# Rope attention: first scores on two pairs of PSUM banks in turn, two value projections among them, and one query projection ahead of the output's wait

## The chip, the cores and the metric

The kernel runs on one core of a Trainium2 chip. The metric is the device time of the whole program in microseconds (us), the median of several executions; smaller is better. PE is the matrix engine (TensorE), PEld its weight load, DVE the vector engine, ACT the scalar engine, POOL GpSimd and SP the engine that issues the transfers.

## What is computed

The reference passes 8 sequences of 512 tokens, 512 wide, through four blocks: a delta-rule attention, a ternary feed-forward block, a rope attention and an FP4 feed-forward block. Each has a layer norm in front, another behind, and a residual. Only the third block is touched here. Cut to what matters:

```
B, S = (2, 512)                                   # run here on 8 sequences
xn = rms_norm(x, rms_w)
q = (xn @ wq + bq).reshape(B, S, NUM_HEADS, HEAD_DIM)      # 16 heads of 32
k = (xn @ wk + bk).reshape(B, S, NUM_HEADS, HEAD_DIM)
v = (xn @ wv + bv).reshape(B, S, NUM_HEADS, HEAD_DIM)
q = apply_rope(q)
k = apply_rope(k)
scores = jnp.einsum('bshd,bthd->bhst', q, k) / jnp.sqrt(jnp.asarray(HEAD_DIM, dtype=x.dtype))
scores = jnp.where(causal, scores, -jnp.inf)
probs = jax.nn.softmax(scores, axis=-1)
out = jnp.einsum('bhst,bthd->bshd', probs, v).reshape(B, S, KEY_DIM)
return out @ wo + bo + residual
```

## The kernel before, in words

The block `rope_attention` (L1806) makes one trip for each of the 8 sequences. Each engine has its own program, written out in order; semaphores (`wait`, L1866) tie the programs together. A trip has these stages on PE (`trip`, L2012).

**Projections.** `project(i, n)` (L1926) is 12 matmuls of 128x512 in fp16: four chunks, each with high and low parts (`three`, L1911). n = 0 to 3 are the keys of the four token tiles, 4 to 7 the queries, 8 to 11 the values. They go to a ring of three PSUM banks, `t_ps`. DVE evacuates keys and queries with `evacuate` (L2182) and turns them with `rotate` and `low`; POOL does half of the products (L2128); ACT cuts the high parts (`high`, L2083). The value tiles are evacuated by `evacuate_v` (L2202). Four key projections of the next sequence stand at the end of a trip, among the normalisation of this one's output. The trip itself begins with six projections (four queries, two values).

**Turn.** `turn_stacks` (L1936) waits for all low parts, then makes 16 groups of four 128x128 transposes, k and q for each of 8 head pairs, k into the banks `s_ps[0]` and `at_ps` in turn, q into `s_ps[1]` and `tp`. ACT copies each k group to `kT` (L2092), DVE each q group to `qT` (L2265). The last two value projections stand behind groups 2 and 5 (`V_TURN`).

**First scores.** For the first two head pairs (`PAIR_LEAD`), `scores` (L1950) writes the masked scores of one unit (a head pair and a token tile of 128 queries against 128 to 512 keys) into the two banks `s_ps`, one for each head. DVE takes the row maxima with two reductions (`maxima`, L2207). The next unit waits for both, as this wait says:

```
if step(j, t, 0) >= 2:
    wait(pe, ev["mx_ready"], i, step(j, t, 1) - 1)
```

After four units DVE writes the shifts (`shifts`, L2212) that a transpose and an ACT copy bring into qT.

**Main loop.** For each of the 8 pairs (L2025) PE makes the scores of the pair two ahead, the shifted scores of this pair (`shifted`, L1971), which ACT puts through the exponential, and the weighing of the pair before it (`weigh`, L1988), which sums the weighted values in `at_ps` and the denominators in `den_ps`. In DVE's queue the maxima stand among steps of the norms (`between`, L2276).

**End.** DVE takes the reciprocal of the denominators (L2287), PE spreads it (`spread`, L2004), DVE normalises and cuts the low part (`cut_low`, L2224). PE waits for the last cut (`at_lo_cut`, L2054) and makes the output projection, 48 matmuls into four banks (`s_ps`, `at_ps`, `den_ps`). DVE adds the output (`add_output`, L2243); PE waits for these adds (`y_out`) ahead of the next turn.

The change touches `turn_stacks`, `scores`, `weigh` and `trip` on PE, and `maxima`, `tiles` (L2229) and `trip` (L2255) on DVE. No transfer by DMA is in any of them.

Of the kernel before, what the change touches and what calls it, by code (L numbers as in the profile page):

```python
# [21 lines left out]
AX = mybir.AxisListType.X  # L22

P = 128
D = 512
SEQS, T = 8, 512
TT = T // P
# [1739 lines left out]
QUADS = HEADS // 4  # L1767
WEDGE = [0, 512, 896, 1152]
PACKED = 1280
V_FIRST, V_TURN = 2, (2, 5)  # L1770
POST_ROOT = 7
PAIR_LEAD = 2
RING = 3
# [32 lines left out]
def rope_attention(nc, x_sb, consts, a, rope_w, seqs=SEQS):  # L1806
# [3 lines left out]
    with ExitStack() as ctx:  # L1810
# [32 lines left out]
        kT, qT = s.sb("kT", [P, SC, T], F16), s.sb("qT", [P, SC, T], F16)  # L1843
# [9 lines left out]
        ln.banks = [s_ps[0], s_ps[1], tp]  # L1853
        turn_ps = (s_ps[0], at_ps), (s_ps[1], tp)
        y_ps = s_ps + [at_ps, den_ps]
        post = LayerNormPost(s, x_sb, half, tmp=res)
        NKQ = 2 * TT
        STEPS = PAIRS * TT * 2
# [7 lines left out]
        def wait(eng, event, i, k=None):  # L1866
            eng.wait_ge(event.sem, event.upto(i, k))

        def rows(e):
            return slice(e * STACK, (e + 1) * STACK)  # L1870

        def step(j, k, e):

            return (j * TT + k) * 2 + e
# [35 lines left out]
        def _(pe):  # L1910
# [15 lines left out]
            def project(i, n):  # L1926

                before = n - RING
                if before >= NKQ:
                    wait(pe, ev["v_ready"], i, before - NKQ + 1)  # L1930
                elif before >= 0:
                    wait(pe, ev["qb_ready"], i, before + 1)
                mm = three(t_ps[n % RING][:, :], tok_parts(ln.hi, ln.lo, n % TT), col_parts(w_hi, w_lo, (D, 0, 2 * D)[n // TT]))
                mm.then_inc((ev["proj_done"] if n < NKQ else ev["v_done"]).sem, 1)

            def turn_stacks(i):  # L1936

                wait(pe, ev["lo_ready"], i)
                wait(pe, ev["slots_set"], i, 0)
                for c in range(SC):  # L1940
                    for n, (st, ready) in enumerate(((k_st, ev["kT_ready"]), (q_st, ev["qT_ready"]))):
                        if c >= 2:
                            wait(pe, ready, i, c - 1)
                        for t in range(TT):
                            mm = pe.transpose(halves16(turn_ps[n][c % 2])[:, t * P:(t + 1) * P], st[:, t, c * P:(c + 1) * P], ident_h[:, :])
                        mm.then_inc(ev["stack_turned"].sem, 1)
                    if c in V_TURN:
                        project(i, NKQ + V_FIRST + V_TURN.index(c))

            def scores(i, j, t):  # L1950

                n = (t + 1) * P
                if step(j, t, 0) >= 2:
                    wait(pe, ev["mx_ready"], i, step(j, t, 1) - 1)
                for e in range(2):
                    pe.matmul(s_ps[e][:, 0:n], qT[rows(e), j, t * P:n], kT[rows(e), j, 0:n], start=True, stop=False)  # L1956
                for part in range(2):
                    for e in range(2):
                        mm = pe.matmul(s_ps[e][:, t * P:n], eye64[rows(e), part, :], future[rows(e), part, :], start=False, stop=(part == 1))  # L1959
                        if part == 1:  # L1960
                            mm.then_inc(ev["score_ready"].sem, 1)

# [25 lines left out]
            def weigh(i, j):  # L1988

                wait(pe, ev["exp_done"], i, step(j + 1, 0, 0))  # L1990
                g = j // 2
                if j % 2 == 0 and g >= 1:
                    wait(pe, ev["at_copied"], i, g)
                for k in range(TT):
                    for e in range(2):
                        a_ = 2 * (j % 2) + e
                        pe.matmul(at_ps[a_ * HD:(a_ + 1) * HD, k * P:T], val[:, k, 2 * j + e, :], wedge(j, e, k), start=(k == 0), stop=(k == TT - 1))  # L1997
                    for e in range(2):
                        b = (2 * (j % 2) + e + 2) % QUADS
                        mm = pe.matmul(den_ps[b * HD:(b + 1) * HD, k * P:T], tally[:, g, :], wedge(j, e, k),  # L2000
                                       start=(g == 0 and k == 0), stop=(g == QUADS - 1 and k == TT - 1))
                mm.then_inc(ev["o_ready"].sem, 1)
# [7 lines left out]
                pe.matmul(s_ps[k % 2][:, :], spread_den[:, k, :], recip[:, :], start=True, stop=True).then_inc(ev["rb_ready"].sem, 1)  # L2010

            def trip(i, first, last):  # L2012
                for n in range(TT, NKQ + V_FIRST):
                    project(i, n)
                if not first:
                    wait(pe, ev["y_out"], i - 1)
# [3 lines left out]
                for j in range(PAIR_LEAD):  # L2020
                    for t in range(TT):
                        scores(i, j, t)
                turn_maxima(i, 0)
                wait(pe, ev["v_ready"], i)
                for j in range(PAIRS):  # L2025
# [25 lines left out]
                    spread(i, k)  # L2051
                if not last:
                    project(i + 1, 3)
                wait(pe, ev["at_lo_cut"], i)  # L2054
                for t in range(TT):
                    three(y_ps[t][:, :], tok_parts(at_hi, at_lo, t), col_parts(wo_hi, wo_lo, 0)).then_inc(ev["y_ready"].sem, 1)
# [1 line left out]
            ln.turned.open(pe)  # L2058
            ln.transposes(pe, 0)
            ln.wait_parts(pe, 0)  # L2060
            for n in range(TT):
                project(0, n)
            pe.wait_ge(masks_ready, 4)
            pe.wait_ge(k_slot_set, 1)
# [116 lines left out]
        def _(dve):  # L2181
# [23 lines left out]
                                         in1=bv[:, :].rearrange("p (h f) -> p h f", f=HD), op0=ALU.mult, op1=ALU.add).then_inc(ev["v_ready"].sem, 1)  # L2205

            def maxima(i, j, t):  # L2207
                for e in range(2):
                    wait(dve, ev["score_ready"], i, step(j, t, e) + 1)
                    dve.reduce_max(mx[:, j % 2, t, e:e + 1], s_ps[e][:, 0:(t + 1) * P], AX).then_inc(ev["mx_ready"].sem, 1)  # L2210

            def shifts(i, j):  # L2212
                wait(dve, ev["mx_ready"], i, step(j + 1, 0, 0))
# [12 lines left out]
                dve.scalar_tensor_tensor(out=at_lo[:, k, :], in0=at[:, k, :], scalar=AS, in1=at_hi[:, k, :],  # L2226
                                         op0=ALU.mult, op1=ALU.subtract).then_inc(ev["at_lo_cut"].sem, 1)

            def tiles(i, first, end, between=()):  # L2229

                between = list(between)
                for n in range(first, end + 2):
                    if n < end:
                        evacuate(i, n)
                    if between:
                        between.pop(0)()
                    if first <= n - 1 < end:
                        rotate(i, n - 1)
                    if n - 2 >= first:
                        low(i, n - 2)  # L2240
                assert not between
# [13 lines left out]
            def trip(i, first, last):  # L2255
                dve.tensor_scalar(ve1[:, :], ln.mv[:, :, 1], LN_EPS, None, ALU.add).then_inc(ev["root_ready"].sem, 1)
                behind = [] if first else post_steps(i - 1)
                tiles(i, TT, NKQ, between=behind[:TT + 1])
                for t in range(V_FIRST):
                    evacuate_v(i, t)  # L2260
                for c in range(SC):
                    wait(dve, ev["stack_turned"], i, 2 * c + 2)
                    if c - 1 in V_TURN:
                        evacuate_v(i, V_FIRST + V_TURN.index(c - 1))
                    dve.tensor_copy(qT[:, c, :], halves16(turn_ps[1][c % 2])).then_inc(ev["qT_ready"].sem, 1)  # L2265
                for j in range(PAIR_LEAD):
                    for t in range(TT):
                        maxima(i, j, t)
                    shifts(i, j)
                wait(dve, ev["rs1_ready"], i)  # L2270

# [22 lines left out]
                else:  # L2294
# [16 lines left out]
                    cut_low(i, 3)  # L2311
                    rotate(i + 1, 3)
                    low(i + 1, 2)
                    low(i + 1, 3)
                add_output(i)
                if last:
# [8 lines left out]
            dve.wait_ge(table_in, 32)  # L2325
            dve.wait_ge(q_cleared, 1)
            tiles(0, 0, TT)
            each_trip(dve, trip, seqs)

        running.close()  # L2330
# [403 lines left out]
```

## Time and profile before

| | |
|---|---|
| median of 3 runs | 3739.74 us (3733.02 to 3745.26) |
| the profiled execution, its own time | 3757.32 us |
| its span in the profile | 3755.3 us |
| mean granted clock of TensorE | 0.903 of full speed |

The span runs from the first to the last instruction of the profiled execution. A row of a timeline has the start, the duration, the engine, the line of the kernel, what is written and read, and in brackets the idle time of the engine before it with what ended it. Rows of the same kind that follow one another are merged (x4). In a table by stage each row is a stretch with its length, the busy time of each engine and the granted clock.

### The profile page before, as it was taken

The numbers are of one execution on the slowest core, as the hardware profiler recorded it, in microseconds if no ns is written. First come the engines' busy times: TensorE is split into PE (matmuls) and PEld (weight loads), VectorE is DVE, ScalarE is ACT, GpSimd is POOL, SyncE is SP. The second block draws the span as 40 slices with busy tenths as digits, with TensorE's granted clock in tenths as the row PEclk, the third lists the DMA queues.
The fourth block names the chain that finished last, engine by engine and source line by source line (L and its number), as shares of the span: only waits on it lengthen the run. The fifth ranks groups of instructions, "written<-read, shape, count | busy, mean of one in ns | idle before, by whom it ended". The sixth has DMA issues, their size and how long they took to land. (4 is left out here: it accounts for less than half of the span.)

```text
span 3755.3 us, 70754 instructions
## 1 busy us (share of the span) xinstructions
PE 3175.1 (85%) x28608; PEld 1800.4 (48%) x28608; DVE 2142.1 (57%) x4148; ACT 1131.8 (30%) x2102; POOL 924.2 (25%) x716
## 2 busy tenths in 40 slices
PE   4899989999898629999977787788778679999998
PEld 2566767667677404444433343334333334444443
DVE  5555654755643377888875656666665564322332
ACT  3234233232330134333324233323422332222221
POOL 0121111211211107777750111111011042111111
PEclk9899889899997659999988898889889889999999
DMA  2000110110000060000000000000000050000000
GB/s 84 13 13 2 36 35 2 35 35 2 24 19 8 23 235 1 0 0 0 0 20 1 1 2 1 1 1 1 1 1 1 4 121 27 11 11 11 11 11 23
DMA packets 40853, 78.02 MB, mean 21 GB/s; under 512 B 4104, under 2 KB 8968, under 8 KB 40584
## 3 DMA queue, kind: packets, MB, share of 16 engines
q1 hardware_dynamic: 40584, 74.06, 6.1%
q8 instruction: 215, 3.52, 0.4%
q14 instruction: 54, 0.44, 0.0%
HBM read 57.27 MB, written 16.78 MB: 20 GB/s over the span
## 5 line engine op out<-in xcount | busy, mean ns | idle before, releaser
L2596 DVE SCALAR_TENSOR_TENSOR fp_h<-fp_up,fp_silu 128x512 f32<-128x512 f32 x88 | 60.9, 692 | 396.1 <-issue 196.3
L2210 DVE TENSOR_REDUCE ra_mx<-ra_s 128x1 f32<-128x128 f32 (+3 forms) x512 | 227.1, 485 | 99.4 <-PE ra_s L1959 93.9
L2100 ACT ACTIVATE ra_prob<-ra_t 128x512 f32<-128x512 f32 (+3 forms) x512 | 196.7, 439 | 149.6 <-PE ra_t L1984 145.6
L2552 POOL TENSOR_TENSOR fp_h_lo<-fp_h,fp_h_hi 128x512 f16<-128x512 f32 x88 | 109.3, 1242 | 516.7 <-ACT fp_h_hi L2528 516.7
L1186 DVE SCALAR_TENSOR_TENSOR da_acc<-da_b,da_taps,da_acc 128x511 f32<-128x511 f32 (+2 forms) x216 | 160.4, 745 | 115.6 <-ACT da_acc L905 110.0
L1608 PE MATMUL tf_y<-tf_w,tf_h_hi 128*128 128x512 bf16 x512 | 195.1, 381 | 32.0 <-DVE tf_h_lo L1731 31.9
L1956 PE MATMUL ra_s<-ra_kT,ra_qT 64*128 64x128 f16 (+3 forms) x512 | 92.8, 359 | 137.8 <-DVE ra_mx L2210 127.1
L1686 POOL TENSOR_TENSOR tf_sq<-tf_h 128x512 f32<-128x512 f32 x120 | 178.1, 1484 | 84.4 <-DVE tf_h L1726 83.3
L1629 PE MATMUL tf_z<-tf_xT_hi,tf_w 128*128 128x512 f16 x512 | 195.9, 383 | 1.4 <-DVE tf_xT_lo L231 1.4
L1630 PE MATMUL tf_z<-tf_xT_lo,tf_w 128*128 128x512 f16 x512 | 195.6, 382 | 0.0
L1609 PE MATMUL tf_y<-tf_w,tf_h_lo 128*128 128x512 bf16 x512 | 194.6, 380 | 0.0
L1691 POOL TENSOR_TENSOR tf_total<-tf_total,tf_sq 128x512 f32<-128x512 f32 x120 | 170.2, 1418 | 9.4
L1726 DVE TENSOR_TENSOR tf_h<-tf_relu 128x512 f32<-128x512 f32 x128 | 136.5, 1067 | 52.9 <-ACT tf_relu L1657 49.9
L1657 ACT ACTIVATE tf_relu<-tf_z 128x512 f32<-128x512 f32 x128 | 76.4, 597 | 292.3 <-PE tf_z L1630 276.2
L1997 PE MATMUL ra_at<-ra_prob,ra_val 128*32 128x512 f32 (+3 forms) x1024 | 162.5, 462 | 0.0
L2000 PE MATMUL ra_den<-ra_prob,ra_tally 128*32 128x512 f32 (+3 forms) x1024 | 162.4, 462 | 0.0
L2477 PE MATMUL fp_gate<-fp_xT_hi,fp_w_hi 128*128 128x512 f16 x352 | 135.8, 386 | 22.1 <-ACT fp_silu L2524 19.2
L700 PE MATMUL da_b<-da_X,da_PB 64*64 64x32 f32 x2304 | 154.0, 232 | 0.2
L702 PE MATMUL da_b<-da_PB,da_X 64*64 64x32 f32 x2304 | 153.8, 231 | 0.0
L1915 PE MATMUL ra_t<-rw_w_hi,ra_xT_hi 128*128 128x512 f16 x384 | 145.6, 379 | 1.4 <-DVE ra_xT_lo L231 1.4
L2132 POOL TENSOR_TENSOR ra_prob<-ra_prob,ra_table 128x256 f32<-128x256 f32 x64 | 60.7, 948 | 349.1 <-DVE ra_prob L2185 349.1
L1916 PE MATMUL ra_t<-rw_w_lo,ra_xT_hi 128*128 128x512 f16 x384 | 145.5, 379 | 0.0
(377 smaller groups left out, 8242.2 us busy)
## 6 DMA issues: line engine op xcount, KB each, us to landing
fp_words<-fp_words SPq DMA_DIRECT2D x33, 256.0 KB
da_x_in<-x SPq DMA_DIRECT2D x8, 1024.0 KB, 5.6
da_x_res<-x SPq DMA_DIRECT2D x8, 1024.0 KB, 5.5
mixed<-da_x_res SPq DMA_DIRECT2D x8, 1024.0 KB, 4.3
io_x<-mixed SPq DMA_DIRECT2D x8, 1024.0 KB, 13.3
out<-io_x SPq DMA_DIRECT2D x8, 1024.0 KB, 4.3
fp_scl<-fp_scales SPq DMA_DIRECT2D x33, 128.0 KB
tq_stage<-W_fc_T SPq DMA_DIRECT2D x16, 256.0 KB, 5.5
```

The lines of the kernel that those rows point to most:

```text
L700: pe.matmul(bank[r, q * 32:(q + 1) * 32], PB[r, g, q, :], sides(X[:, m:m + 1, :], n, 1)[r, 0], start=True, stop=True)
L1186: dve.scalar_tensor_tensor(out=ac, in0=B[bank][:, 0:T - back], scalar=taps[:, n, TAPS - 1 - back:TAPS - back], in1=ac, op0=ALU.mult, op1=A ...
L1608: pe.matmul(y_ps[t][:, :], hh[:, n % 2, tok], w2[:, n, :], start=(n == 0), stop=False)
L1609: mm = pe.matmul(y_ps[t][:, :], hl[:, n % 2, tok], w2[:, n, :], start=False, stop=(n == HC0 - 1))
L1629: pe.matmul(z_ps[n % 2][:, :], w1[:, k, hid], ln.hi[:, k, :], start=(k == 0), stop=False)
L1630: mm = pe.matmul(z_ps[n % 2][:, :], w1[:, k, hid], ln.lo[:, k, :], start=False, stop=(k == KC - 1))
L1686: pool.tensor_tensor(total[:, :] if n == 0 else sq[:, :], h[:, n % 2, :], h[:, n % 2, :], ALU.mult).then_inc(ev["sq_ready"].sem, 1)
L1691: pool.tensor_tensor(total[:, :], total[:, :], sq[:, :], ALU.add).then_inc(ev["total_ready"].sem, 1)
L1997: pe.matmul(at_ps[a_ * HD:(a_ + 1) * HD, k * P:T], val[:, k, 2 * j + e, :], wedge(j, e, k), start=(k == 0), stop=(k == TT - 1))
L2000: mm = pe.matmul(den_ps[b * HD:(b + 1) * HD, k * P:T], tally[:, g, :], wedge(j, e, k), start=(g == 0 and k == 0), stop=(g == QUADS - 1 and ...
L2100: act.activation(wedge(j, e, k), t_ps[step(j, k, e) % RING][:, k * P:T], ACT.Exp, scale=SCORE_SCALE).then_inc(ev["exp_done"].sem, 1)
L2210: dve.reduce_max(mx[:, j % 2, t, e:e + 1], s_ps[e][:, 0:(t + 1) * P], AX).then_inc(ev["mx_ready"].sem, 1)
```

## The change

`lead_ps` names two pairs of banks, `s_ps` and (`at_ps`, `den_ps`). The units of the first two head pairs use them in turn, and each waits for the maxima of the unit two back. The two value projections that stood in the turn go behind units 1 and 4 (`V_LEAD`), and their evacuations behind the maxima of units 2 and 5. The first weighing gets a wait for all sixteen maxima of the first scores. Query projection 0 of the next sequence goes behind key projection 3, ahead of the wait for `at_lo_cut`; its evacuation goes between two `low` steps of DVE. For the first sequence both stand in the opening.

```diff
-V_FIRST, V_TURN = 2, (2, 5)
+V_FIRST, V_LEAD = 2, (1, 4)
...
+        lead_ps = (s_ps, (at_ps, den_ps))
...
-                    if c in V_TURN:
-                        project(i, NKQ + V_FIRST + V_TURN.index(c))
...
-                n = (t + 1) * P
-                if step(j, t, 0) >= 2:
-                    wait(pe, ev["mx_ready"], i, step(j, t, 1) - 1)
+                n, u = (t + 1) * P, j * TT + t
+                banks = s_ps
+                if j < PAIR_LEAD:
+                    banks = lead_ps[u % 2]
+                    if u >= 2:
+                        wait(pe, ev["mx_ready"], i, 2 * (u - 1))
+                else:
+                    wait(pe, ev["mx_ready"], i, 2 * u)
                 for e in range(2):
-                    pe.matmul(s_ps[e][:, 0:n], qT[rows(e), j, t * P:n], kT[rows(e), j, 0:n], start=True, stop=False)
+                    pe.matmul(banks[e][:, 0:n], qT[rows(e), j, t * P:n], kT[rows(e), j, 0:n], start=True, stop=False)
...
                 g = j // 2
+                if j == 0:
+                    wait(pe, ev["mx_ready"], i, 2 * TT * PAIR_LEAD)
...
             def trip(i, first, last):
-                for n in range(TT, NKQ + V_FIRST):
+                for n in range(TT + 1, NKQ + V_FIRST):
                     project(i, n)
...
                         scores(i, j, t)
+                        if j * TT + t in V_LEAD:
+                            project(i, NKQ + V_FIRST + V_LEAD.index(j * TT + t))
...
                 if not last:
                     project(i + 1, 3)
+                    project(i + 1, TT)
                 wait(pe, ev["at_lo_cut"], i)
...
-            for n in range(TT):
+            for n in range(TT + 1):
                 project(0, n)
...
             def maxima(i, j, t):
+                banks = lead_ps[(j * TT + t) % 2] if j < PAIR_LEAD else s_ps
...
-            def tiles(i, first, end, between=()):
+            def tiles(i, first, end, between=(), begun=0):
...
-                    if n < end:
+                    if first + begun <= n < end:
                         evacuate(i, n)
...
-                tiles(i, TT, NKQ, between=behind[:TT + 1])
+                tiles(i, TT, NKQ, between=behind[:TT + 1], begun=1)
...
-                    if c - 1 in V_TURN:
-                        evacuate_v(i, V_FIRST + V_TURN.index(c - 1))
                     dve.tensor_copy(qT[:, c, :], halves16(turn_ps[1][c % 2])).then_inc(ev["qT_ready"].sem, 1)
...
                         maxima(i, j, t)
+                        if j * TT + t - 1 in V_LEAD:
+                            evacuate_v(i, V_FIRST + V_LEAD.index(j * TT + t - 1))
...
                     low(i + 1, 2)
+                    evacuate(i + 1, TT)
                     low(i + 1, 3)
...
             tiles(0, 0, TT)
+            evacuate(0, TT)
```

## Rows read from the trace of the kernel before

**Rows 1.** The head of the page.

```profile
span 3755.3 us, 70754 instructions
```

**Rows 2.** Table by stage, trip of the second sequence; the second column is the length.

```profile
core 0: us, PE busy (x) PEld busy (x) DVE busy (x) ACT busy (x) POOL busy (x), PEclk, DMA share, GB/s
2061.00:2190.60 129.60, 103.68 (x953) 50.41 (x953) 82.37 (x178) 44.36 (x100) 18.06 (x17) 0.89 0.01 1
2074.90:2078.80 3.90, 0.02 (x1) 0.03 (x2) 3.84 (x8) 1.26 (x2) 1.19 (x3) 0.83 0.00 0
2078.80:2084.30 5.50, 5.50 (x14) 1.92 (x15) 2.80 (x4) 0.63 (x1) 2.00 (x1) 0.50 0.01 1
...
2091.90:2107.40 15.50, 15.50 (x73) 6.97 (x72) 11.42 (x29) 2.52 (x4) 5.48 (x6) 1.00 0.00 1
...
2138.00:2147.00 9.00, 7.74 (x84) 3.69 (x84) 6.90 (x18) 3.55 (x9) 0.00 (x0) 0.62 0.01 2
2147.00:2153.80 6.80, 5.37 (x88) 2.76 (x84) 6.35 (x14) 3.45 (x9) 4.29 (x4) 1.00 0.01 2
```

**Rows 3.** List of waits in the rope stage: us in total, times, longest.

```profile
PE ra_s L1915 <- DVE ra_at_lo L2226: 30.0, 8, 3.9
```

**Rows 4.** Table by stage: the first and the last of the eight output projections, and the sum.

```profile
2078.78:2091.65 12.87, 12.87 (x48) 5.28 (x48) 4.71 (x6) 0.63 (x1) 2.00 (x1) 0.79 0.00 1
...
2979.27:2989.42 10.15, 10.15 (x47) 4.62 (x48) 2.07 (x3) 0.00 (x0) 0.00 (x0) 1.00 0.00 0
sum 100.01, PE 100.01 PEld 41.60 DVE 35.10 ACT 4.41 POOL 14.04; mean PE 12.50 PEld 5.20 DVE 4.39 ACT 0.55 POOL 1.75
```

**Rows 5.** Timeline of PE, two matmuls at the start of an output projection.

```profile
2080.03 0.63 PE L1915 MATMUL ra_s<-rw_wo_hi,ra_at_hi 128*128 128x512 f16 x1
2080.46 0.63 PE L1916 MATMUL ra_s<-rw_wo_lo,ra_at_hi 128*128 128x512 f16 x1
```

**Rows 6.** Timeline of DVE: the last cut and the first output add.

```profile
2077.51 1.21 DVE L2226 SCALAR_TENSOR_TENSOR ra_at_lo<-ra_k_st,ra_at_hi 128x512 f16<-128x512 f32 x1
...
2084.11 0.69 DVE L2247 SCALAR_TENSOR_TENSOR ra_res<-ra_s,ra_res 128x512 f32<-128x512 f32 x1 [2.70 <-PE ra_s L1917]
```

**Rows 7.** Table by stage: the turn stage of the second trip, and the sum of eight.

```profile
2107.41:2118.86 11.45, 9.54 (x89) 5.94 (x89) 5.23 (x12) 4.45 (x8) 0.21 (x1) 1.00 0.01 2
...
sum 89.17, PE 76.09 PEld 47.58 DVE 41.42 ACT 35.60 POOL 1.84; mean PE 9.51 PEld 5.95 DVE 5.18 ACT 4.45 POOL 0.23
```

**Rows 8.** Timeline of ACT in this turn stage: four of the eight copies.

```profile
2107.83 0.60 ACT L2092 ACTIVATE ra_kT<-ra_s 128x512 f16<-128x512 f16 x1 [1.07 <-PE ra_s L1945]
2108.32 0.59 ACT L2092 ACTIVATE ra_kT<-ra_at 128x512 f16<-128x512 f16 x1
2108.91 0.60 ACT L2092 ACTIVATE ra_kT<-ra_s 128x512 f16<-128x512 f16 x1
2112.06 0.60 ACT L2092 ACTIVATE ra_kT<-ra_at 128x512 f16<-128x512 f16 x1 [2.54 <-PE ra_at L1945]
```

**Rows 9.** Table by stage: the first-score stage of the second trip, and the sum of eight.

```profile
2118.86:2131.34 12.48, 5.20 (x52) 2.30 (x52) 7.51 (x19) 0.60 (x1) 0.00 (x0) 0.62 0.00 0
...
sum 100.04, PE 41.59 PEld 18.49 DVE 60.32 ACT 4.78 POOL 0.00; mean PE 5.20 PEld 2.31 DVE 7.54 ACT 0.60 POOL 0.00
```

**Rows 10.** Timeline of DVE: two value evacuations, then units 0 to 3 and their shifts.

```profile
2107.14 1.28 DVE L2204 SCALAR_TENSOR_TENSOR ra_val<-ra_t,ra_bv 128x512 f32<-128x512 f32 x2
...
2119.22 0.49 DVE L2210 TENSOR_REDUCE ra_mx<-ra_s 128x1 f32<-128x128 f32 x2 [0.51 <-PE ra_s L1959]
2120.20 0.76 DVE L2210 TENSOR_REDUCE ra_mx<-ra_s 128x1 f32<-128x256 f32 x2 [0.49 <-PE ra_s L1959]
2121.49 1.02 DVE L2210 TENSOR_REDUCE ra_mx<-ra_s 128x1 f32<-128x384 f32 x2 [0.54 <-PE ra_s L1959]
2123.43 1.29 DVE L2210 TENSOR_REDUCE ra_mx<-ra_s 128x1 f32<-128x512 f32 x2 [0.91 <-PE ra_s L1959]
2124.97 0.20 DVE L2216 SCALAR_TENSOR_TENSOR ra_q_st<-ra_mx,ra_q_st 128x8 f16<-128x8 f32 x1
```

More of the change, by code:

```diff
@@ L1946, in turn_stacks @@
                         mm.then_inc(ev["stack_turned"].sem, 1)
-                    if c in V_TURN:
-                        project(i, NKQ + V_FIRST + V_TURN.index(c))
             def scores(i, j, t):
-                n = (t + 1) * P
-                if step(j, t, 0) >= 2:
-                    wait(pe, ev["mx_ready"], i, step(j, t, 1) - 1)
+                n, u = (t + 1) * P, j * TT + t
[6 more added lines that the diff above has]
+                    wait(pe, ev["mx_ready"], i, 2 * u)
                 for e in range(2):
-                    pe.matmul(s_ps[e][:, 0:n], qT[rows(e), j, t * P:n], kT[rows(e), j, 0:n], start=True, stop=False)
+                    pe.matmul(banks[e][:, 0:n], qT[rows(e), j, t * P:n], kT[rows(e), j, 0:n], start=True, stop=False)
                 for part in range(2):
                     for e in range(2):
-                        mm = pe.matmul(s_ps[e][:, t * P:n], eye64[rows(e), part, :], future[rows(e), part, :], start=False, stop=(part == 1))
+                        mm = pe.matmul(banks[e][:, t * P:n], eye64[rows(e), part, :], future[rows(e), part, :], start=False, stop=(part == 1))
                         if part == 1:
@@ L2207, in maxima @@
             def maxima(i, j, t):
+                banks = lead_ps[(j * TT + t) % 2] if j < PAIR_LEAD else s_ps
                 for e in range(2):
                     wait(dve, ev["score_ready"], i, step(j, t, e) + 1)
-                    dve.reduce_max(mx[:, j % 2, t, e:e + 1], s_ps[e][:, 0:(t + 1) * P], AX).then_inc(ev["mx_ready"].sem, 1)
+                    dve.reduce_max(mx[:, j % 2, t, e:e + 1], banks[e][:, 0:(t + 1) * P], AX).then_inc(ev["mx_ready"].sem, 1)
             def shifts(i, j):
```

## The prediction, made before the change was run

> **What bounds the kernel now.** The page gives the scale: a span of 3755.3 us [rows 1]. The profiled execution took 3757.3 us, 17.6 us above the median of 3739.7 us, so every sum below is made against 3757.3 and then lowered by 17.6. I assume that these 17.6 us lie around the work and not in the stages that the change touches.
>
> The second view is the table by stage of the second sequence's trip [rows 2]. The reader is to see a trip of 129.6 us in which no engine is busy throughout (PE 103.7 us, DVE 82.4, ACT 44.4): it is a chain of stages, each ended by another engine. Three of them have a hole in PE. Ahead of the output projection PE does nothing for 3.90 us, and the 5.50 us after it run at a granted clock of 0.50, the lower of its two levels (1.2 of 2.4 GHz). The list of waits says how often: PE's first output matmul waited for DVE's `at_lo` 8 times, 30.0 us in all, at most 3.9 [rows 3].
>
> The table of the eight output projections shows what the low clock costs [rows 4]. The first takes 12.87 us, the last 10.15 us at clock 1.00; all eight take 100.01 us, so the first seven average 12.84. The wait ahead of the last one is what is left of the 30.0 us after seven of 3.9, that is 2.7 us, and no slow stretch follows it. The slow matmuls start 0.43 us apart [rows 5], the fast ones 0.21 (10.15/48). DVE's side of the hole is its last `at_lo` cut, which ends at 2077.51 + 1.21 = 2078.72; after it DVE has 2.70 us of idle time before the first output add at 2084.11 [rows 6].
>
> The turn stage takes 11.45 us in this trip and 89.17 us over eight [rows 7], with two value projections inside it on PE. ACT, which copies kT, is busy for only 4.45 us of it. In its timeline the copies come in bursts of three, 0.49 and 0.59 us apart, and then wait 2.54 us for PE, which is in a projection [rows 8]. The first-score stage takes 12.48 us, 100.04 over eight, at a clock near 0.62, with PE busy for 5.20 us [rows 9]; there PE and DVE alternate, since one pair of banks is reduced before the next pair may be written. DVE's timeline of that stage has the prices: 0.49, 0.76, 1.02 and 1.29 us for the two reductions of a unit, 0.91 us of idle time ahead of the widest [rows 10].
>
> **The change part by part.** *Query projection 0 ahead of the wait.* It is 12 matmuls; the six projections now done at the trip's start take 15.50 us [rows 2], so 2.58 us each. Its bank is free once projection 1 is evacuated, long before. PE does it inside the 3.90 us, about 1.3 us of waiting stay, and the trip's start gets one projection shorter: 7 trips x 2.58 = 18.1 us off the path (the last trip has no successor; the first projects its own in the opening, worth nothing). The cut that ends the wait keeps its place in DVE's queue. The added evacuation comes behind it, between two `low` steps, about 1.1 us in DVE's 2.70 us of idle time [rows 6]. Without that cover, with the output matmuls fast, the first output add may start some 0.5 us late, which nobody waits for until the turn, five projections later. POOL's product of that tile moves with it and runs in front of an idle stretch. Bounds: nothing gained if the wait grew by as much, 3.9 x 7 = 27 us at best.
>
> *The clock behind that wait.* With 1.3 us of waiting in place of 3.9, I take the output projection at the last trip's 10.15 us, since its longer wait left the clock at 1.00. The first seven take 100.01 - 10.15 = 89.86 us now, 71.05 then: 18.8 us. Bounds: 0 and 18.8.
>
> *Two value projections out of the turn stage.* What stays is 16 groups of four transposes on PE, 8 ACT copies and 8 DVE copies. The nearest row is ACT's own pace inside a burst [rows 8]: 0.42 us from the first transpose to the first copy, eight copies at 0.54, some 0.2 us to the first score, together 5.0 us. So 89.17 - 8 x 5.0 = 49 us off. Bounds: 4.9 us is the least that ACT's 4.45 us allows; if each copy waited for its own transposes (0.60 after 0.42, 1.02 each) it would be 8.2 us and the gain 24 us. I take the pace, as the ring of two banks is what already makes the bursts.
>
> *First scores on two pairs of banks.* I lay the stage out from the first score, S, by the rows [rows 10], at full clock. DVE reduces units 0 and 1 by S+1.5. PE does the value projection from S+0.4 to S+3.0, so unit 2 is ready only at S+3.5: this hole of 2 us is new. Then DVE does unit 2 (to 4.5), an evacuation of 0.64 us, unit 3 (6.3), the shifts (0.45, from 2124.72 to 2125.17), unit 4 (7.2). PE's second projection runs from S+4.7 to S+7.3, so unit 5 is reduced from 7.75 to 8.5; evacuation, unit 6 (10.1), unit 7 (11.3). The main loop's first score asks for all sixteen maxima, as before, and starts at S+11.3 against S+12.48. So 100.04 - 8 x 11.3 = 9.6 us off. The saving by double banks is mostly spent on hiding the projections, which is why the gain appears in the turn stage. Bounds: DVE's own work, 7.1 + 0.9 + 1.3 = 9.3 us, would give 26 us; the cold ends stand under the rivals. The added wait of the first weighing asks for maxima that a score ahead of it has already waited for: nothing. The weighing of v needs `v_ready` at S+9.1, before S+11.3: nothing.
>
> Sum: 18.1 + 18.8 + 49.2 + 9.6 = 95.7 us. 3757.3 - 95.7 = 3661.6; less 17.6, **3644 us**.
>
> **The rivals.** *The second value projection runs cold.* For it: this stage stands at 0.62 now. Against it: PE would be busy with projections for about 5 of 11 us, and pair 2 of the main loop, with PE busy 5.37 of 6.80 us, holds 1.00 [rows 2]. At 0.43 us a matmul [rows 5] that projection takes 5.1 us, unit 5 comes 2.9 us later, and the stage takes 14.6 us: 26 us back, 3670. The Trainium skill, in "TensorE: Matmul & The Clock Gate", section "A second HAM failure mode: psum-queue depth-cycling", says that cycling through PSUM banks makes PE pause briefly so often that its clock swings between the levels. That speaks against this change, and by it the sum would be this rival's or the next one's. The 0.62 of the stage, on one pair of banks, agrees with it. *Both cold:* 17.1 us a stage, 46 us back, 3690.
>
> *The output projection stays cold:* 18.8 us back, 3663. Against it the last trip [rows 4].
>
> *The turn stage does not do what the change says*, because copies and transposes take turns even without projections: 8.2 us, 26 us back, 3670. Against it the bursts of three [rows 8].
>
> *The main loop's first pairs gain too.* Pair 1 takes 9.00 us at 0.62 where pair 2 takes 6.80 at 1.00 [rows 2]. If a busier stage ahead left it warm, 8 x 2.2 = 17 us more, 3627. Against it: pair 0 has no weighing, so PE still has little to do there.
>
> *Slower:* the clock does not come back in pairs 2 to 7 of the main loop. Pair 1 loses 2.2 us at 0.62, so 2.9 at 0.50; six pairs lose 17.4 us a trip, 139 over eight, and the time is 3644 + 139 = 3783. It passes the old time once the loss exceeds 12 us a trip, four pairs. For it: the loop starts behind a stage with a new rhythm. Against it: today's much colder stage still gives 1.00 in pair 2.
>
> **How the numbers follow.** Forecast 0.52; second projection cold 0.16; both cold 0.07; output cold 0.07; turn serial 0.05; main loop gains 0.08; slower 0.03; 0.02 for these cancelling to nothing. The likeliest case gives 3644. The range runs from 3615, the main-loop case with the lower bound of the first-score stage half reached, to 3692, just beyond both cold; the turn and output cases lie inside. 0.3%, about 11 us, is what a measurement of this kernel can tell from no change. Faster: every case but the last two, 0.95; same 0.02; slower 0.03.
>
> **What the changed profile would show.** Right: PE waits about 1.3 us for `at_lo` in seven trips; the output projections at 10.2 us and clock 1.00; five projections at the trip's start; turn stages near 5 us with ACT copying in one run of eight; first-score stages near 11.3 us with a DVE hole of 2 us after unit 1. Wrong: matmuls 0.43 us apart in the value projections, turn stages above 6 us, or pair 2 of the main loop below clock 1.00.

## The result, and the profile after

The kernel after takes **3663.48 us** (median of 4 runs, 3662.80 to 3674.47) beside 3742.50 us (4 runs, 3733.02 to 3747.08) for the kernel before: a ratio of 0.9766 with a 95% interval of 0.9737 to 0.9795, or about 79 us. It is faster. The profiled execution of the kernel after took 3663.52 us, so it lies on its median.

The head of the page of the kernel after, to be set against [rows 1]:

```profile
span 3661.5 us, 70723 instructions
```

The span is 93.8 us shorter; the prediction's sum was 95.7. Where it went is read from tables by stage of the kernel after: the second trip's turn with the sum of eight, its first scores with the sum, two main loops with the sum, an output projection up to the next turn, the last output projection, and the sum of those eight. The columns are as in [rows 2]:

```profile
2090.26:2095.28 5.02, 4.39 (x66) 3.60 (x66) 4.21 (x10) 4.40 (x8) 0.21 (x1) 1.00 0.00 0
...
sum 40.08, PE 35.06 PEld 28.87 DVE 33.34 ACT 35.08 POOL 1.86; mean PE 4.38 PEld 3.61 DVE 4.17 ACT 4.39 POOL 0.23
...
2095.28:2106.96 11.68, 8.44 (x76) 4.02 (x77) 8.23 (x21) 0.60 (x1) 0.00 (x0) 0.98 0.01 2
...
sum 93.65, PE 67.50 PEld 32.22 DVE 66.01 ACT 4.78 POOL 0.00; mean PE 8.44 PEld 4.03 DVE 8.25 ACT 0.60 POOL 0.00
...
2106.96:2167.77 60.81, 48.49 (x637) 24.37 (x638) 38.21 (x92) 31.26 (x78) 6.51 (x6) 0.86 0.01 2
2225.72:2284.67 58.95, 46.20 (x637) 23.59 (x638) 38.11 (x93) 31.15 (x79) 6.50 (x6) 0.91 0.01 1
...
sum 481.37, PE 381.80 PEld 191.32 DVE 293.70 ACT 247.30 POOL 50.53; mean PE 47.73 PEld 23.91 DVE 36.71 ACT 30.91 POOL 6.32
...
2066.93:2090.26 23.33, 23.32 (x109) 10.55 (x110) 16.50 (x35) 3.15 (x5) 7.50 (x7) 1.00 0.00 1
...
2884.22:2896.01 11.79, 11.79 (x47) 5.04 (x48) 2.08 (x3) 0.00 (x0) 0.00 (x0) 0.86 0.00 0
...
sum 175.45, PE 175.37 PEld 78.68 DVE 117.67 ACT 22.06 POOL 52.63; mean PE 21.92 PEld 9.83 DVE 14.71 ACT 2.76 POOL 6.58
```

The lines of the kernel before that belong to these and are not in [rows 4], [rows 7] or [rows 9]: the sum of its main loops, an output projection up to the next turn, the last output projection, and the sum of those eight.

```profile
sum 478.68, PE 378.46 PEld 190.20 DVE 293.69 ACT 247.18 POOL 50.51; mean PE 47.31 PEld 23.78 DVE 36.71 ACT 30.90 POOL 6.31
...
2078.78:2107.41 28.63, 28.63 (x121) 12.39 (x122) 16.14 (x35) 3.15 (x5) 7.49 (x7) 0.90 0.00 1
...
2979.27:2989.37 10.10, 10.10 (x47) 4.62 (x48) 2.07 (x3) 0.00 (x0) 0.00 (x0) 1.00 0.00 0
sum 210.59, PE 210.57 PEld 91.17 DVE 115.16 ACT 22.05 POOL 52.61; mean PE 26.32 PEld 11.40 DVE 14.39 ACT 2.76 POOL 6.58
```

Set against each other, over all eight trips (the seven stretches to the next turn are the sum of the eight less the last output projection):

| stage | before, us | after, us | difference | predicted |
|---|---|---|---|---|
| turn | 89.17 | 40.08 | -49.1 | -49.2 |
| first scores | 100.04 | 93.65 | -6.4 | -9.6 |
| main loop | 478.68 | 481.37 | +2.7 | 0 |
| end of the loop to the output projection | 135.59 | 135.21 | -0.4 | 0 |
| output projection to the next turn, 7 trips | 200.49 | 163.66 | -36.8 | -18.1 - 18.8 = -36.9 |
| output projection of the last trip | 10.10 | 11.79 | +1.7 | 0 |
| sum, first turn to last output projection | 1014.07 | 925.76 | -88.3 | -95.7 |

The other 5.5 us of the 93.8 lie outside: the first turn starts at 1970.25 us in place of 1975.30, behind two blocks that the change does not touch (1964 to 1988 in the profiled executions of this study), and 0.4 us are gained after the last projection. Nothing in the change accounts for the first of these.

**The wait and the clock behind it.** The list of waits of the kernel after has this row, to be read beside [rows 3]:

```profile
PE ra_s L1916 <- DVE ra_at_lo L2236: 11.5, 8, 2.2
```

Seven waits of 1.32 us and the last of 2.24 make 11.5. PE's timeline shows what stands behind either: a first output projection, then the last one.

```profile
2066.93 0.39 PE L1916 MATMUL ra_s<-rw_wo_hi,ra_at_hi 128*128 128x512 f16 x1 [1.32 <-DVE ra_at_lo L2236]
2067.16 0.38 PE L1917 MATMUL ra_s<-rw_wo_lo,ra_at_hi 128*128 128x512 f16 x1
2067.38 0.38 PE L1918 MATMUL ra_s<-rw_wo_hi,ra_at_lo 128*128 128x512 f16 x1
...
2884.22 0.39 PE L1916 MATMUL ra_s<-rw_wo_hi,ra_at_hi 128*128 128x512 f16 x1 [2.24 <-DVE ra_at_lo L2236]
...
2884.93 0.63 PE L1916 MATMUL ra_s<-rw_wo_hi,ra_at_hi 128*128 128x512 f16 x1
2885.35 0.63 PE L1917 MATMUL ra_s<-rw_wo_lo,ra_at_hi 128*128 128x512 f16 x1
```

After 1.32 us of idle time the matmuls start 0.22 us apart and stay so; the stretch to the next turn is at 1.00, the upper level of 2.4 GHz. After 2.24 us the matmuls fall to 0.42 us apart, the lower level [rows 5], from the fourth on.

**The turn.** ACT's timeline of the second turn in the kernel after, as [rows 8]:

```profile
2090.68 0.60 ACT L2101 ACTIVATE ra_kT<-ra_s 128x512 f16<-128x512 f16 x1 [1.07 <-PE ra_s L1946]
2091.17 0.59 ACT L2101 ACTIVATE ra_kT<-ra_at 128x512 f16<-128x512 f16 x1
2091.77 0.60 ACT L2101 ACTIVATE ra_kT<-ra_s 128x512 f16<-128x512 f16 x1
...
2094.48 0.60 ACT L2101 ACTIVATE ra_kT<-ra_at 128x512 f16<-128x512 f16 x1
```

The eight copies run through: from the first start to the last start are 3.80 us, seven steps of 0.54.

**The first scores.** DVE's timeline of this stage in the kernel after, as [rows 10]:

```profile
2095.64 0.49 DVE L2220 TENSOR_REDUCE ra_mx<-ra_s 128x1 f32<-128x128 f32 x2 [0.51 <-PE ra_s L1963]
...
2096.38 0.41 DVE L2220 TENSOR_REDUCE ra_mx<-ra_den 128x1 f32<-128x256 f32 x1
2098.95 1.02 DVE L2220 TENSOR_REDUCE ra_mx<-ra_s 128x1 f32<-128x384 f32 x2 [2.16 <-PE ra_s L1963]
2099.89 0.68 DVE L2213 SCALAR_TENSOR_TENSOR ra_val<-ra_t,ra_bv 128x512 f32<-128x512 f32 x1
...
2103.43 0.43 DVE L2220 TENSOR_REDUCE ra_mx<-ra_at 128x1 f32<-128x256 f32 x1 [0.82 <-PE ra_den L1963]
...
2106.23 0.68 DVE L2220 TENSOR_REDUCE ra_mx<-ra_den 128x1 f32<-128x512 f32 x1
```

Units 0 and 1 are reduced without a break, on `ra_s` and then on `ra_at` and `ra_den`. Then DVE stands for 2.16 us, the hole that was forecast after unit 1, and for 0.82 us ahead of unit 5, whose scores PE makes behind the second projection.

### The profile page after: what moved, and what is told of

The parts are those of the page before. It is cut to its first block and busy times, and to the rows that moved or that the text cites. A ratio compares the mean times of both kernels' runs of the same rounds, so it can differ in the third digit from the quotient of the medians.

```text
span 3661.5 us, 70723 instructions
## 1 busy us (share of the span) xinstructions
PE 3142.4 (86%) x28567; PEld 1791.7 (49%) x28608; DVE 2140.9 (58%) x4148; ACT 1131.5 (31%) x2102; POOL 924.7 (25%) x716
## 5 line engine op out<-in xcount | busy, mean ns | idle before, releaser
L2220 DVE TENSOR_REDUCE ra_mx<-ra_s 128x1 f32<-128x128 f32 x448 | 194.2, 475 | 86.4 <-PE ra_s L1963 82.6
L1608 PE MATMUL tf_y<-tf_w,tf_h_hi 128*128 128x512 bf16 x472 | 179.8, 381 | 24.0 <-DVE tf_h_lo L1731 23.9
L1960 PE MATMUL ra_s<-ra_kT,ra_qT 64*128 64x128 f16 x448 | 76.3, 337 | 95.3 <-DVE ra_mx L2220 89.7
L1918 PE MATMUL ra_t<-rw_w_hi,ra_xT_lo 128*128 128x512 f16 x384 | 145.5, 379 | 0.0
```

What stands on the lines that cost most here:

```text
L1608: pe.matmul(y_ps[t][:, :], hh[:, n % 2, tok], w2[:, n, :], start=(n == 0), stop=False)
L2220: dve.reduce_max(mx[:, j % 2, t, e:e + 1], banks[e][:, 0:(t + 1) * P], AX).then_inc(ev["mx_ready"].sem, 1)
```

## The experiments

The theory was the prediction's. A ratio is to the kernel before on the same chip; stage sums are over eight trips and stand against the table above.

**1. The query projection alone.** Of the change only these lines, with what goes with them in `tiles` and in the opening of the first sequence:

```diff
-                for n in range(TT, NKQ + V_FIRST):
+                for n in range(TT + 1, NKQ + V_FIRST):
...
                     project(i + 1, 3)
+                    project(i + 1, TT)
                 wait(pe, ev["at_lo_cut"], i)
...
+                    evacuate(i + 1, TT)
...
```

> The kernel before with only the query projection moved ahead of the output's wait. Theory (the move fills the wait and the shorter wait leaves the clock up): seven trips lose 2.58 us of projection and about 2.7 us of slow output matmuls, 5.3 x 7 = 37 us less, ratio 0.990; the first seven output projections near 10.2 us, turn and first-score stages unchanged. Rival (the clock falls for another reason): the output projections stay at 12.8 us and the gain is 18 us, ratio 0.995.

Measured: 3738.50 us, ratio 0.9951 (0.9927 to 0.9974), near the rival's time, yet not for its reason: the waits fell to 1.3 us and the output projections ran at the upper level. The loss lies elsewhere. Views of this kernel, in order: a row of DVE's list of waits; DVE's timeline at the start of a trip; PE's at the turn that follows; two turns in the table by stage, the last of them as in the kernel before; and the instruction queue in the table of transfers, from 2100 to 2860 us.

```profile
DVE ra_ve L2257 <- issue: 20.9, 5, 4.3
...
2349.80 0.17 DVE L2257 TENSOR_SCALAR ra_ve<-ra_ln_mv 128x4 f32<-128x4 f32 x1 [4.20 <-issue]
...
2359.70 0.40 PE L1945 MATMUL ra_s<-ra_ident_h,ra_k_st 128*128 128x128 f16 x4 [1.87 <-DVE ra_q_st L2201]
...
2359.70:2372.89 13.19, 11.27 (x88) 6.54 (x89) 5.27 (x12) 4.45 (x8) 0.26 (x1) 0.87 0.01 2
...
2876.40:2887.22 10.82, 9.44 (x90) 5.94 (x89) 5.12 (x12) 4.45 (x8) 0.58 (x1) 1.00 0.00 0
...
q14 instruction: 29, 0.24, 0.1%
```

In trips three to seven DVE stands at the first instruction of its loop for 4.1 to 4.3 us and waits for nothing the profile shows. Trips two to seven are repeats of one loop, so these are the five places where DVE goes back to the loop's start. Over these 760 us queue 14 moves 29 packets of instructions; in the kernel before it moves 4. DVE is then late with the low parts, PE waits 1.87 us ahead of the turn, and the clock falls inside it (0.87): five turns of 13.1 to 13.2 us in place of 11.2. The stretch ahead of these turns, from the output projection on, takes 25.3 to 25.4 us, where the two trips without a stall have 23.3. The sum of turns is 98.96 in place of 89.17. The main loops take 484.20 us, 5.5 more than before, and it is not shown that the stall has to do with that. So these lines alone are worth 10.3 us from first turn to last projection, where 37 were expected.

**2. The rest of the change alone.** The kernel after without the lines of experiment 1.

> The change without the query projection: two value projections among the first scores, two pairs of banks. Theory (the parts add up): turn stages 5.0 us, first-score stages 11.7 us, 49 + 6 us less and the main loops within 3 us in sum of before, 52 us less in all, ratio 0.986; output projections 12.8 us as before. Rival (the low clock ahead of the trip reaches into the later stages, so the parts need each other): turn above 6 us or first scores above 13 us, a gain under 40 us.

Measured: 3698.86 us, ratio 0.9855 (0.9817 to 0.9893). Turns 40.06, first scores 93.69, output projection to the turn 212.70, first turn to last projection 960.4: 53.6 us less than before, as expected. The kernel after needs 37.2 us less between output projection and turn (175.45) and 2.9 more in the main loops, 34.7 less in all: among the rest of the change the query projection brings nearly the 36.9 that were forecast.

**3. Two pairs of banks alone.** The value projections stay in the turn.

```diff
+        lead_ps = (s_ps, (at_ps, den_ps))
...
+                    banks = lead_ps[u % 2]
+                    if u >= 2:
+                        wait(pe, ev["mx_ready"], i, 2 * (u - 1))
...
```

> Two pairs of banks for the first scores, but the value projections left in the turn stage. Theory (the first scores are bound by PE and DVE taking turns on one pair): DVE then reduces nearly without a break, the stage takes 7.6 to 8.2 us in place of 12.5, the turn stage stays at 11.2; 35 to 39 us less, ratio 0.990. Rival (DVE's reductions or PE's low clock bind it whatever the banks): 11 us or more, a gain under 12 us.

**4. The move alone.** The projections stand among the first scores, all on one pair of banks: `lead_ps = (s_ps, s_ps)`, and each unit waits for the one before it.

> The value projections moved among the first scores, but these on one pair of banks as before. Theory (the projections hide beside DVE only where a score is ahead of them): turn stages 5.0 us, first-score stages near 14.9 us, 49 us less and 19 us more, 30 us less, ratio 0.992. Rival (the projections hide on one pair as well): first-score stages near 12.5 us, 49 us less, ratio 0.987. Second rival (projections at the low clock): above 17 us, a gain under 13 us.

Measured: the banks alone 3714.67 us, ratio 0.9893 (0.9846 to 0.9940), the move alone 3726.16, ratio 0.9900 (0.9869 to 0.9931). The stage with the banks came out as expected, at 7.6 us on average; with the move it takes 15.4 us, where 14.9 were expected. From first turn to last projection the two are 37.4 and 26.6 us below the kernel before. The second trip's first scores in the tables by stage of either kernel, with the sum of eight, experiment 3 first:

```profile
2111.19:2118.74 7.55, 4.49 (x52) 2.17 (x53) 6.94 (x19) 0.60 (x1) 0.00 (x0) 0.72 0.00 0
...
sum 60.57, PE 36.96 PEld 17.78 DVE 55.70 ACT 4.78 POOL 0.00; mean PE 4.62 PEld 2.22 DVE 6.96 ACT 0.60 POOL 0.00
```

```profile
2112.18:2127.52 15.34, 9.49 (x76) 4.21 (x78) 8.62 (x21) 0.60 (x1) 0.00 (x0) 0.93 0.01 2
...
sum 123.52, PE 75.88 PEld 33.53 DVE 69.18 ACT 4.78 POOL 0.00; mean PE 9.49 PEld 4.19 DVE 8.65 ACT 0.60 POOL 0.00
```

The banks bring 100.04 - 60.57 = 39.5 us in the stage, with DVE busy for 6.94 of 7.55 us. The move gives 49.1 us in the turn (40.09) and takes 23.5 in the first scores. In the kernel after both act, and the two projections cost 93.65 - 60.57 = 33.1 us of the 39.5: this is where the banks' gain goes.

The four kernels also answer for the clock of that stage. With no projection in it, it stands at 0.60 to 0.65 on one pair of banks (before) and 0.61 to 0.74 on two (experiment 3); with projections at 0.84 to 1.00 on one pair (experiment 4) and 0.98 to 1.00 on two (after). Among these four the projections decide, not the number of banks. They are not all that moves it: experiments 9 and 10 below, on two pairs and without a projection there either, have 0.75 to 0.85 and 0.69 to 0.89, behind a turn that has lost its projections too.

**5 and 6. The stall of experiment 1 moved.** Experiment 1 with 64, then 160 waits that are met already, ahead of DVE's loop, so that the loop's instructions lie elsewhere:

```diff
             evacuate(0, TT)
+            for _ in range(64):
+                dve.wait_ge(table_in, 32)
```

> The run with the query projection alone again, with 64 waits that are already met in DVE's program ahead of its loop, so that the loop lies elsewhere in memory. Theory (the 4.2 us in which DVE stood at its loop's start in five trips was the fetching of instructions, and not the edit): without it the stages ahead of the turn take 23.3 us in all seven trips, the turn 11.2 us, and the gain is 37 us, ratio 0.990. Rival (the stall belongs to the edit, whatever the place): again about 20 us of DVE idle time at the loop's start, turns of 13.2 us, ratio 0.995.

> The run with the query projection alone and 160 met waits in DVE's program ahead of its loop. Theory (DVE's stall at its loop's start is instruction loading and depends on where the loop lies): with the loop moved again the stall and the packets of instruction queue 14 change from 29 in six trips; if they fall under 10, the stages between the output projection and the turn take 23.3 us in every trip. Rival (the edit's own order makes the stall): again 29 packets and 18 to 21 us of DVE idle time at the loop's start.

Measured with 64: 3728.99 us, ratio 0.9930 (0.9907 to 0.9953). DVE stood six times, 18.2 us in all, with the same 29 packets: 3.0 to 3.2 us in the same five trips, and 2.68 us in the first trip, right behind the 64 waits. PE reached the turn in time (88.77), but the stretch ahead of it took 24.2 to 24.4 us in these five trips. So 64 waits shortened the stall and did not remove it. With 160 there is one execution, of 3746.18 us, so only its stages are read: 23.3 to 23.5 us in all seven trips as in the kernel after. Its row in DVE's list of waits and its instruction queue over the same 760 us:

```profile
DVE ra_ve L2257 <- issue: 7.4, 1, 7.4
...
q14 instruction: 4, 0.03, 0.0%
```

The 7.4 us stand in the first trip, right behind the 160 waits. With 64 waits it was 2.68 us, 0.04 to 0.05 us a wait in either run, so this looks like the waits' own time (an estimate from these two figures). In the loop no stall is left. So the stall at the loop's start goes with packets of instructions and hangs on where the program lies; the projection alone does not bring it. With 160 the query projection's gain is complete in its stages, but the main loops took 487.10 us, 8.4 more than before; first turn to last projection came to 25.4 us less.

**7. Only the waiting filled.** The kernel before, with a projection's 12 matmuls, whose result nothing reads, ahead of the wait:

```diff
+                if not last:
+                    wait(pe, ev["qb_ready"], i + 1, 2)
+                three(t_ps[TT % RING][:, :], tok_parts(ln.hi, ln.lo, 0), col_parts(w_hi, w_lo, 0))
                 wait(pe, ev["at_lo_cut"], i)
```

> The kernel before with 12 more matmuls of the query projection's shape ahead of the output's wait in all eight trips, their result overwritten; nothing is moved. Theory (the long wait is what lets the clock fall ahead of the output projection): output projections near 10.2 us, 2.7 x 7 = 19 us less, turn and first-score stages as before, ratio 0.995. Rival (only what leaves the trip's start counts): output projections stay near 12.8 us, ratio 1.000.

Measured: 3732.84 us, ratio 0.9950 (0.9932 to 0.9968). The table by stage of this kernel, an output projection up to the next turn:

```profile
2070.62:2096.53 25.91, 25.91 (x120) 11.73 (x121) 16.15 (x35) 3.15 (x5) 7.50 (x7) 1.00 0.00 1
```

It stands at 1.00 and is 25.91 us long in all seven trips, 28.64 on average before: 2.73 a trip, 19 us, with nothing moved. Useless matmuls in the wait make the kernel faster, which shows the clock term by itself. The main loops took 4.8 us more than before (483.45), and nothing in this edit accounts for that.

**8. The holes of the first scores.** The kernel after, with each value projection in two halves behind units 2, 3, 5 and 6 and evacuated behind units 4 and 6:

```diff
-V_FIRST, V_LEAD = 2, (1, 4)
+V_FIRST, V_LEAD = 2, {2: (2, 0), 3: (2, 2), 5: (3, 0), 6: (3, 2)}
+V_OUT = {4: 2, 6: 3}
...
```

> The changed kernel with each value projection in two halves, behind units 2 and 3 and behind 5 and 6, the evacuations behind the maxima of units 4 and 6. Theory (the hole of 2 us in DVE, while PE is in a whole projection, is what the first-score stage still pays): the longest idle stretch of DVE there falls to 0.5 us, the stage takes 9.6 us in place of 11.7, 17 us less than the changed kernel, ratio to the kernel before 0.972. Rival (DVE's own work binds): 11 us or more, ratio 0.976.

Measured: 3660.01 us, ratio 0.9736 (0.9709 to 0.9762), between the two. The stage of the second trip:

```profile
2104.69:2114.93 10.24, 8.69 (x76) 3.86 (x76) 8.37 (x21) 0.60 (x1) 0.00 (x0) 1.00 0.01 2
```

It takes 10.24 us in place of 11.68 (82.16 in place of 93.65 over eight), and the longest idle time of DVE in it is 0.78 us. So the hole of 2.16 us came from a projection in one piece, and was worth 11.5 us over eight trips, not the 17 expected.

**9. The projections out of the first scores.** The kernel after, with the last two value projections in quarters among the steps of the main loop's first two pairs, into `at_ps` and `den_ps`:

```diff
+V_STEPS = {(0, 0): [(2, 0)], (0, 1): [(2, 1)], (0, 2): [(2, 2), (2, 3)], (0, 3): [(3, 0), (3, 1)], (1, 0): [(3, 2)], (1, 1): [(3, 3)]}
+V_OUT = {(0, 3): 2, (1, 2): 3}
...
```

> The changed kernel with the last two value projections not among the first scores but in quarters behind the shifted scores of the main loop's pairs 0 and 1, into the two banks that the first weighing takes later. Theory (the first scores need no projection, and pairs 0 and 1 have idle time on PE and a low clock): first-score stages 7.6 us, main loops 1.3 us longer by the two evacuations and 1 to 2 us shorter by the clock, 25 to 40 us less than the changed kernel, ratio to the kernel before 0.966 to 0.970. Rival (the first pairs are as tight as the first scores): main loops 4 us longer, ratio 0.976.

Measured: 3641.49 us, ratio 0.9706 (0.9684 to 0.9728). Two sums of eight in this kernel's tables by stage, the first scores and the main loops:

```profile
sum 59.85, PE 33.58 PEld 16.67 DVE 55.70 ACT 4.78 POOL 0.00; mean PE 4.20 PEld 2.08 DVE 6.96 ACT 0.60 POOL 0.00
...
sum 484.38, PE 399.07 PEld 197.84 DVE 301.94 ACT 249.03 POOL 50.55; mean PE 49.88 PEld 24.73 DVE 37.74 ACT 31.13 POOL 6.32
```

The first scores take 33.8 us less than in the kernel after, and the loops, with 24 more matmuls and two more evacuations each, only 3.0 more, which is less than such sums differ by where the loops hold the same work (last section): there PE had the room.

**10. Half a projection more in the wait.** Experiment 9, with half of the next query projection ahead of the wait too:

```diff
+                project(i, TT + 1, range(2, KC))
...
                     project(i + 1, TT)
+                    project(i + 1, TT + 1, range(2))
...
```

> The run with the value projections in the main loop's first pairs, and half of query projection 1 (six matmuls) behind query projection 0, ahead of the output's wait. Theory (what stays of the wait is idle time that PE can still work in): the wait falls from 1.32 us to under 0.1 us and the trip's start gets 1.3 us shorter, 7 x 1.3 = 9 us less than that run, ratio to the kernel before 0.968. Rival (DVE is then late at the turn, as it was in the run with the query projection alone): PE waits there as long as it gained, ratio 0.9706.

Measured: **3624.25 us** (5 runs, 3613.53 to 3632.65), ratio 0.9642 (0.9614 to 0.9670), the fastest kernel here. Its table by stage, an output projection up to the next turn, and the last one:

```profile
2066.10:2088.13 22.03, 22.03 (x103) 9.98 (x104) 16.39 (x35) 3.15 (x5) 7.49 (x7) 1.00 0.00 1
...
2845.20:2855.31 10.11, 10.11 (x47) 4.62 (x48) 2.08 (x3) 0.00 (x0) 0.00 (x0) 1.00 0.00 0
```

The list of waits has only the last trip's 2.7 us left, and the seven stretches are 1.3 us shorter on average than in the kernel after: the 1.3 us that query projection 0 had left of the wait.

**11. The last wait filled.** The kernel after with nine matmuls that nothing reads ahead of the last trip's wait.

> The changed kernel with nine more matmuls of the query projection's shape ahead of the output's wait of the last trip, their result not used. Theory (the last output projection's 11.8 us come from the 2.24 us of waiting ahead of it): the wait falls to 0.3 us and the last output projection takes 10.15 us. Rival (the clock falls there because of the thin work before, whatever the wait): it stays above 11 us.

Measured: one execution of 3667.78 us. The last wait fell to 0.72 us and the last output projection took 10.10 us. This does not settle that the wait's length decides: the kernel before and experiments 1, 4 and 10 have 10.1 us behind waits of 2.58 to 2.67 us, experiments 2, 5 and 8 have 11.5 to 11.65 behind 2.58, and experiments 3, 6 and 9, like the kernel after, have 11.8 behind shorter waits of 2.24 to 2.28 us.

## Why the prediction was right, and where it was wrong

**The turn** was right by its price and its reason: 5.02 us a trip against 5.0, at ACT's pace inside a burst. Experiment 4 shows it by itself (40.09).

**The query projection** was right in size: 36.8 us against 36.9 in seven trips. Its two halves are told apart by experiment 7 (the clock, 19 us against 18.8) and by the wait left (1.32 us against 1.3). DVE's cover held: its first output add, at 2071.10 us, starts without idle time, and the next one already waits 0.55 us for PE. But the evidence given for the clock was weak. It leaned on the last trip, where 2.7 us of waiting, by a subtraction (2.58 in the trace), had left the clock up [rows 4]; in the kernel after 2.24 us in the same place did not, and 1.7 us went there. What carries the term is that no wait of 1.3 us in these runs was followed by slow output matmuls, and experiment 7. Nor did the text see that this part alone can meet the stall of experiment 1.

**The first scores** were right in mechanism and mis-sized: 6.4 us for 9.6. The stage was laid out to end 11.3 us after its start and ended after 11.68. It had the first projection end at 3.0 us, and the next score started at 3.19 (2098.47): the projection began 0.09 us later than laid out, and PE's change from it back to scores, for which nothing was set, takes 0.31 us where matmuls otherwise start 0.21 to 0.22 apart (the timeline of PE in the kernel after):

```profile
2098.16 0.38 PE L1918 MATMUL ra_t<-rw_w_hi,ra_xT_lo 128*128 128x512 f16 x1
2098.47 0.34 PE L1960 MATMUL ra_s<-ra_kT,ra_qT 64*128 64x384 f16 x2
```

The second projection was to start at 4.7 us and started at 5.02 (2100.30), since unit 4's scores ahead of it began at 4.75 and took 0.27. From there on the stage kept its distance to the layout.

**The rivals of the clock** fell: the value projections ran at the upper level, so neither the second projection alone nor both ran cold. The Trainium skill ("TensorE: Matmul & The Clock Gate", section "A second HAM failure mode: psum-queue depth-cycling") says that in a kernel which cycles through PSUM banks PE pauses briefly so often that the clock swings between its levels. The trace does not bear out that the cycling itself decides: with a second pair of banks alone the stage's clock stood at 0.61 to 0.74, against 0.60 to 0.65 before, and with projections in the pauses it stood at 0.98 to 1.00 on the same two pairs.

**The main loop** had no term and gave back 2.7 us. The same program took 58.95 and 60.81 us in trips that take turns. Pairs 1 and 2 of the second and of the third trip in the table by stage of the kernel after, cut as in [rows 2]:

```profile
2113.60:2122.60 9.00, 7.84 (x68) 3.58 (x72) 7.24 (x18) 3.55 (x9) 0.00 (x0) 0.50 0.01 2
2122.60:2129.40 6.80, 5.37 (x80) 2.62 (x76) 4.96 (x11) 3.45 (x9) 3.24 (x3) 0.92 0.00 0
...
2232.40:2241.40 9.00, 7.81 (x91) 3.73 (x86) 6.60 (x17) 3.55 (x9) 0.00 (x0) 0.62 0.01 2
2241.40:2248.20 6.80, 5.37 (x86) 2.77 (x84) 6.72 (x14) 3.64 (x10) 4.67 (x4) 1.00 0.01 2
```

In the second trip the clock comes back later: 0.50 and 0.92 where the third trip has 0.62 and 1.00, as in [rows 2]. The fourth and sixth trip are like the second. So the first pairs did not gain, against the rival that had them warm, and a sign that the prediction named as wrong, pair 2 below 1.00, does stand in these trips. That is what the slower rival spoke of, but the main loops lost 0.3 us a trip on average, where that rival needed 12 to pass the old time. Nor are the 2.7 us shown to be a price of the change: experiment 11, the same program but for the end of the last trip, had main loops of 478.09 us.

**The level** is the step that failed. The sum gave 3661.6 us for a profiled execution, and that of the kernel after took 3663.5. Then 17.6 us were taken off, since the profiled execution before stood that far above its median and these were assumed to lie around the work. That assumption was wrong: the distance belonged to the executions or the chip, which of them is open, and not to the kernel. The kernel before has medians of 3755.2 to 3757.4 us on the three chips of the experiments (9 to 19 runs each), at the level of its profiled execution, and 3742.5 where the kernel after was timed; the profiled execution of the kernel after has no such distance to its median. Hence 3644 against 3663, and a gain of 79 us on that chip where 95.7 were summed. No trace shows the kernel before at the level of 3742.5, so in which stages it was faster there stays open. As a ratio the forecast was 3644 / 3739.74 = 0.9744, near the lower end of the measured interval. That the sum itself came within 1.9 us is in part luck, since misses cancel: 3.2 in the first scores, 2.7 in the main loops and 1.7 in the last projection against 5.05 ahead of the first turn that the change did not make. And 3663 is also the number of the rival with the output projection cold; it did not happen, as the seven stretches at 1.00 show.

Two figures are not what their own sums give. The lower end of the range: 3627 less half of the 16 us between 26 and 9.6 is 3619, not 3615; and the cold second projection is put at 14.6 us a stage, where its 2.9 us on top of 11.3 give 14.2. Nothing hangs on either.

## What to carry to other kernels

Idle time of PE is worth more than its length where a low clock follows it, so look for work whose inputs are ready already, and price the stretch behind the wait too. Double banks and moved work are priced apart: here the banks were worth 39.5 us and the projections put among the scores ate 33.1 of them, while in the first two pairs of the main loop there was room for nearly all of it. And a time forecast from a profiled execution keeps that execution's own level, or is given as a ratio; its distance to a median of three runs is no property of the kernel.

## What had not been expected of the hardware

**A loop's start can stall on instructions.** The 4.2 us of DVE in experiment 1 changed with the place of the program: 3.0 to 3.2 with 64 waits ahead of the loop, none in it with 160. From 2100 to 2860 us queue 14 moved 29 packets in the two kernels with the stall, and 4 to 7 in all the others. The Trainium skill ("Runtime: NRT & Kernel Launch", section "Instruction fetch mechanics") says that a taken branch whose target is not among the instructions held makes the engine wait until they are fetched. Experiment 1 agrees: its five stalls stand at the five branches back to the loop's start, with 29 packets beside them; the kernels before and after take the branch of the same loop without a stall.

**The clock behind one and the same wait differs.** In experiment 3 seven waits of 3.9 us were followed by stretches of 27.26 to 28.87 us to the next turn, where the kernel before took 28.55 to 28.71; 2.58 us in the last trip gave an output projection of 10.1 or 11.5 us. Trips two to seven of experiment 7, the same work each, had main loops of 57.87 to 62.33 us, and the sums of eight ran from 478 to 487 us over kernels whose loops hold the same work. What decides this stays open; going by these sums, a forecast of such a kernel can resolve some 5 to 10 us, as an estimate.
